# A graph attention layer on eight cores: order of loads, row buffers, roots and tables in the projection stage

## The chip, the cores and the metric

The kernel runs on the eight cores of one Trainium2 chip. Each core computes 1024 of the 8192 output rows and makes all the node features it needs for itself; the cores exchange nothing. A run's time is the device time of the slowest core, in microseconds (us). The time of a kernel is the median of its runs.

## What is computed

```python
h = jnp.maximum(_layernorm(x, axis=-1), 0.0)          # x: 8192 x 256
hh = (h @ W.T).reshape(n, 8, 32)
s_src = jnp.einsum('nhd,hd->nh', hh, a_src)
s_dst = jnp.einsum('nhd,hd->nh', hh, a_dst)
attn = s_src[:, None, :] + s_dst[None, :, :] + adj[:, :, None] * We[:, 0] + be
attn = jnp.where((adj > 0)[:, :, None], attn, -jnp.inf)
attn = softmax(leaky_relu(attn, 0.2), axis=1)
out = x + jnp.einsum('ijh,jhd->ihd', attn, hh).reshape(n, 256) + h @ Wr.T + br
```

There are 8 heads of 32 columns, `adj` is 8192 x 8192 with few entries above zero, and all values are 32-bit floats.

## The kernel before

The nodes are rolled so that a core's own 1024 rows are tiles 0 to 7 of 64 tiles of 128 nodes. The program is written by hand, one instruction stream for each engine, with semaphores between them; within a stream the order is fixed.

**Projection stage.** All of x (8 MB) is loaded into the tile `xs`, in the parts that `XPARTS` lists, on SP's queue, with the columns of a (`acol`), We (`w_all`), be and br between the first parts. ScalarE's (ACT's) own queue carries W, W transposed and Wr transposed. For each tile t VectorE (DVE) makes the statistics (`stat`, `aggregate`; for tiles past the eighth they run `AHEAD` tiles early), GpSimd (POOL) makes the reciprocal roots for a group of tiles (`root`, groups in `ROOTS`), ACT normalises (`normal`), TensorE (PE) transposes (`flip_x`), ACT copies back (`flipped`) and PE multiplies by W and by the two products of W and a (`project`, L1222), for the eight own tiles by Wr too (L1230). DVE keeps the logits (`rest`, L911) and, for own tiles, adds the residual that POOL prepared (`with_residual`, L582). ACT makes weights from the logits (`weight`, L736), and DVE multiplies the projected rows by them (`weigh`, L932) into a buffer `hs` of two batches of four tiles; SP stores each batch to DRAM (`store_table`). `weight` waits until the batch stored two batches ago has left its buffer, and `project` can be five tiles ahead of `weigh` (`PROJ_RING`).

Each 16 tiles are a quarter: POOL combines their logits (`quarter`), PE turns them (`turn_quarter`), DVE copies (`keep_quarter`), POOL splits them in three bfloat16 parts (`split`) and SP stores them. DVE takes the largest and smallest logits of a quarter (`quarter_ends`) and fills six tiles `sel` (`fill_sel`, L947, from tile `SEL_AT` on).

**Attention.** The 8192 nodes by 256 rows of one block are cut into 12 units of 4 or 6 tiles; four blocks make 48 units. SP loads a unit's part of adj (`load_raw`, two buffers), POOL makes two tables from it (`tables`, four steps, L562 to L576: five operations of one 128 x 1024 or 128 x 1536 tensor or more). Tables of units 0 and 1 are made between the projection's steps, at the tiles of `TABLE_STEPS`; from unit 2 on after the last quarter. For each unit and head ACT and DVE put adj into a PSUM tile (`inject`, `inject_last`), PE adds the node terms (`row`, L1291), DVE takes the larger of it and zero plus a table (`score`, L1036), ACT takes exp (L777) and PE accumulates numerators and denominators with rows loaded from the store (`chunk`, L1318, L1315; `load_pair`, eight buffers). The order of all 384 scores is `ORDER`, with `slot` giving places.

**Handover.** When all rows are weighed, PE clears its banks, runs warming products on zeros (`keep_warm`, L1255) and turns the ranges (`ends`, L1270); DVE finds their tops (`top_ends`), and after the first score it takes back the spread ranges (`spread_ends`), after the second it finds the shift of the exp (`find_shift`). The first exp waits for that shift.

## Time and profile before

| | us |
|---|---|
| median of 3 runs | 796.07 (795.84 to 797.86) |
| the profiled execution | 800.29 |
| its span, slowest core (6) | 798.5 |
| spans of the eight cores | 785.3 to 798.5 |

| engine, slowest core | busy us | share |
|---|---|---|
| PE | 739.7 | 93% |
| DVE | 696.7 | 87% |
| ACT | 638.9 | 80% |
| POOL | 616.3 | 77% |

Each instruction of an engine has a row with its start, its length, its line and, where the engine stood idle before it, how long and what released it. DMA transfers have the time from their issue to their landing. The windows give, for a stretch, the busy time of each engine, the clock that TensorE was granted (1.00 is 2.4 GHz, 0.50 is 1.2 GHz), the share of the 16 DMA engines that was busy, and what they moved.

### The profile page before, as it was taken

How to read it: one execution, taken by the hardware profiler on the slowest of the kernel's cores; microseconds unless marked ns; L12 is line 12 of the kernel's file. 1: busy time of each engine (PE TensorE's matmuls, PEld its weight loads, DVE VectorE, ACT ScalarE, POOL GpSimd, SP SyncE). 2: the span in 40 equal slices, each digit the busy share in tenths (PEclk: the TensorE clock that was granted, in tenths of full speed). 3: DMA queues.
4: the chain of work that ended last, by engine and by line, in shares of the span. 5: the costliest groups of instructions: out<-in, count | busy, mean ns of one | idle time of the engine just before them, and what ended most of it. 6: DMA issues, size and time to landing. Idle time of an engine off the chain costs nothing.

```text
span 798.5 us, 24616 instructions; the slowest of 8 cores (785.3 to 798.5 us)
## 1 busy us (share of the span) xinstructions
PE 739.7 (93%) x10767; PEld 327.3 (41%) x10767; DVE 696.7 (87%) x784; ACT 638.9 (80%) x602; POOL 616.3 (77%) x438
## 2 busy tenths in 40 slices
PE   3879888989999999999999999999999999999995
PEld 1757663323444333334443333344433333444332
DVE  2657964969999999999999999999999999999991
ACT  1346662969999888899998888999988889999881
POOL 3426891799998779999987799999877999998600
PEclk9989998989999999999999999999999999999998
DMA  6976376323433343334333443444334434433210
GB/s 173 297 160 143 111 186 141 91 84 108 122 120 88 97 137 113 113 117 139 121 96 89 132 118 113 117 137 122 96 90 134 116 112 114 142 118 97 64 29 18
DMA packets 102795, 94.13 MB, mean 118 GB/s; under 512 B 15896, under 2 KB 101912, under 8 KB 102680
## 3 DMA queue, kind: packets, MB, share of 16 engines
q1 hardware_dynamic: 101864, 91.70, 40.6%
q8 instruction: 86, 1.41, 0.8%
q10 hardware_dynamic: 816, 0.79, 0.3%
q14 instruction: 29, 0.24, 0.1%
HBM read 80.77 MB, written 11.70 MB: 116 GB/s over the span
## 4 chain that ended last, share of the span: by engine, by line
PE 58%; DVE 26%; DMA 6%; POOL 4%; issue 3%; ACT 2%; SPq 1%; DVEq 0%; ACTq 0%; POOLq 0%
DVE ps L1036 21%; PE den_bank L1315 21%; PE num_bank L1318 20%; PE v L1291 11%; PE v L1222 3%; DMA table_dram<-stage 3%; DMA ps<-in_L_gnn_br_dram 2%; ACT v L771 1%; DVE v L1048 1%; POOL tbl L573 1%; DVE stage L932 1%; PE den_bank L1230 1%; DMA raw<-in_adj_dram 1%; PE v L1195 1%; DVE sel L947 1%
## 5 line engine op out<-in xcount | busy, mean ns | idle before, releaser
L1036 DVE SCALAR_TENSOR_TENSOR ps<-v,tbl 128x1536 f32<-128x1536 f32 (+2 forms) x389 | 581.9, 1555 | 26.3 <-PE v L1291 21.7
L777 ACT ACTIVATE ps<-ps,shift 128x1536 f32<-128x1536 f32 (+1 forms) x384 | 537.0, 1429 | 60.7 <-DVE ps L1036 43.3
L1318 PE MATMUL num_bank<-ps,table 128*32 128x256 f32 x4096 | 262.8, 386 | 0.0
L1315 PE MATMUL den_bank<-ps,table 128*2 128x256 f32 x4096 | 255.5, 379 | 0.0
L1291 PE MATMUL v<-drow,sel 27*128 27x256 bf16 x2048 | 152.1, 274 | 17.4 <-ACT v L771 12.9
L1318 PEld LDWEIGHTS num_bank<-ps,table 128*32 128x32 f32 x4096 | 114.5, 110 | 96.9 <-issue 41.1
L573 POOL TENSOR_TENSOR tbl<-pen,raw 128x1536 f32<-128x1536 f32 (+1 forms) x48 | 150.0, 3125 | 3.8
L576 POOL TENSOR_TENSOR tbl<-tbl,pen 128x1536 f32<-128x1536 f32 (+1 forms) x48 | 149.8, 3121 | 3.6
L1315 PEld LDWEIGHTS den_bank<-ps,table 128*2 128x2 f32 x4096 | 88.1, 84 | 111.2 <-issue 38.6
L1291 PEld LDWEIGHTS v<-drow,sel 27*128 27x128 bf16 x2048 | 44.1, 92 | 181.4 <-issue 90.1
L570 POOL TENSOR_SCALAR tbl<-raw 128x1536 f32<-128x1536 f32 (+1 forms) x48 | 63.9, 1330 | 45.9 <-DVE ps L1036 43.3
L562 POOL TENSOR_SCALAR pen<-raw 128x1536 f32<-128x1536 f32 (+1 forms) x48 | 63.6, 1326 | 8.8 <-POOL tbl L576 6.1
L1222 PE MATMUL v<-ps 128*128 128x280 f32 x204 | 60.0, 419 | 10.3 <-ACT ps L725 5.4
L564 POOL TENSOR_SCALAR pen<-pen 128x1536 f32<-128x1536 f32 (+1 forms) x48 | 63.9, 1332 | 4.0
L566 POOL TENSOR_SCALAR pen<-pen 128x1536 f32<-128x1536 f32 (+1 forms) x48 | 63.9, 1332 | 4.0
L771 ACT ACTIVATE v<-raw 128x1024 f32<-128x1024 f32 (+2 forms) x48 | 43.1, 898 | 16.5 <-DVE ps L1036 11.9
L718 ACT ACTIVATE ps<-ps 128x256 f32<-128x256 f32 x64 | 37.8, 591 | 22.9 <-POOL ps L593 22.9
L1222 PEld LDWEIGHTS v<-ps 128*128 128x128 f32 x204 | 36.2, 198 | 17.9 <-ACT ps L725 6.6
L725 ACT ACTIVATE ps<-v 128x256 f32<-128x256 f32 x64 | 24.2, 378 | 22.7 <-PE v L1195 22.4
L1195 PE MATMUL v<-eye,ps 128*128 128x128 f32 x128 | 25.7, 284 | 16.0 <-issue 9.8
L1048 DVE TENSOR_SCALAR v<-raw 128x512 f32<-128x512 f32 x46 | 32.0, 695 | 5.0
L853 DVE BATCH_NORM_STATS2 ps<-ps 128x6 f32<-128x256 f32 x64 | 26.2, 416 | 3.7 <-DMA ps<-in_x_dram 3.7
(131 smaller groups left out, 255.1 us busy)
## 6 DMA issues: line engine op xcount, KB each, us to landing
table<-table_dram SPq DMA_DIRECT2D x128, 268.0 KB, 3.4
raw<-in_adj_dram SPq DMA_DIRECT2D x32, 768.0 KB, 4.9
table_dram<-stage SPq DMA_DIRECT2D x16, 536.0 KB, 5.9
raw<-in_adj_dram SPq DMA_DIRECT2D x16, 512.0 KB, 3.9
ps<-in_x_dram SPq DMA_DIRECT2D x3, 2048.0 KB, 21.9
sel<-col_dram SPq DMA_DIRECT2D x256, 6.0 KB
ps<-in_x_dram SPq DMA_DIRECT2D x1, 1024.0 KB, 16.1
resid_dram<-ps SPq DMA_DIRECT2D x1, 1024.0 KB, 10.4
```

The source lines that it names most:

```text
L562: gp.tensor_scalar(pens, here, NEAR, 0.0, ALU.min, ALU.max).then_inc(pen_step, 1)
L564: gp.tensor_scalar(pens, pens, BIG, 1.0 / NEAR, ALU.mult, ALU.mult).then_inc(pen_step, 1)
L566: gp.tensor_scalar(pens, pens, -BIG, 1.0, ALU.add, ALU.mult).then_inc(pen_step, 1)
L570: gp.tensor_scalar(up, here, -(1.0 + KAPPA), 0.0, ALU.mult, ALU.add).then_inc(pen_step, 1)
L573: gp.tensor_tensor(down, pens, here, ALU.add).then_inc(pen_step, 1)
L576: gp.tensor_tensor(up, up, pens, ALU.add).then_inc(tables_ready, 1)
L777: nc.scalar.activation(here, here, ACT.Exp, bias=shift[:, m:m + 1], scale=scales[m]).then_inc(p_ready, 1)
L1036: ins = v.scalar_tensor_tensor(ps[:, u % 2, m, lo:hi], V[u % 2][:, lo:hi], 0.0, tbl[:, u % TBL_RING, bass.ds(which[m], 1), lo:hi].rearrang ...
L1222: ins = mm(projA[t % PROJ_RING][:, 0:C + LG], hnT[:, t % 4, c, :], wall[:, c, 0:C + LG], start=(c == 0), stop=(c == CK - 1))
L1291: ins = mm(V[u % 2][:, a * IB:(a + 1) * IB], sel[rows, s, r, m, :], drow[rows, ib, :], start=False, stop=False, skip_group_check=True)
L1315: ins = mm(DEN[g * D:g * D + 2, :], table[:, s, j, C + 3 * g + part:C + 3 * g + part + 2], p, start=False, stop=False, skip_group_check=True)
L1318: ins = mm(NUM[part][g * D:(g + 1) * D, :], table[:, s, j, m * D:(m + 1) * D], p, start=False, stop=False, skip_group_check=True)
```

## The change

- x comes in parts of four tiles (the first two of two). Nine parts, 32 tiles, are issued at once; each later part is issued behind the store of one batch of rows. We comes right behind the first part, br behind the third, be behind the fifth, and the two columns of a go to the head of ACT's queue.
- Of the chain on w, DVE makes `w_low` and `w_kap` ahead of the product of W and a, the rest behind the statistics of tiles 4 to 7.
- Roots are made for eight tiles at a time past the eighth tile, and statistics run up to 18 tiles early (`stats_until`).
- `hs` has four batches; the two new ones lie in the last four pair buffers, whose first loads come when all rows are stored.
- POOL makes the tables of unit 2 in the stage as well, from a copy of its adj that SP loads, once the residual rows are stored, into the place of those rows. The steps of units 0 and 1 are earlier. DVE waits for the third tables ahead of score (1, 5), whose place they overlap.
- `fill_sel` runs at tiles 12, 15, 18, 21, 24 and 27.
- The last quarter's ends are taken in two pieces (12 tiles, then 4). Two warming products instead of eight; the ranges are turned and spread ahead of the first score, the shift is found after the first score, and the last quarter is turned after the second row and kept after the second score.
- The adj of unit 3 is loaded ahead of the store of the last quarter.

```diff
...
-XPARTS = [(0, 2), (2, 8), (8, 16), (16, 32), (32, 48), (48, 64)]
-ROOTS = [(0, 2), (2, 8)] + [(t, t + 4) for t in range(8, T, 4)]
-AHEAD = 12
-TABLE_STEPS = {26: (0, 0), 28: (0, 1), 30: (0, 2), 34: (0, 3), 38: (1, 0), 42: (1, 1), 46: (1, 2), 50: (1, 3)}
-SEL_AT = 32
+HS_RING = 4
+XPARTS = [(0, 2), (2, 4)] + [(t, t + 4) for t in range(4, T, 4)]
+XFIRST = 9
+ROOTS = [(0, 2), (2, 4), (4, 8)] + [(t, t + 8) for t in range(8, T, 8)]
+TABLE_STEPS = {13: (0, 0), 15: (0, 1), 18: (0, 2), 20: (0, 3), 23: (1, 0), 26: (1, 1), 28: (1, 2), 31: (1, 3),
+               35: (2, 0), 39: (2, 1), 41: (2, 2), 44: (2, 3)}
+SEL_AT = 12
...
+def stats_until(t):
+
+    return min(T, 8 + 2 * (t + 1) if t < OT else t + 18)
...
-        hs = stage[:, 0:2 * BT * HX].rearrange("p (b t c) -> p b t c", b=2, t=BT)
+        hs = [stage[:, k * BT * HX:(k + 1) * BT * HX].rearrange("p (t c) -> p t c", t=BT) for k in range(2)]
+        hs += [table[:, k:k + 2].rearrange("p s t c -> p (s t) c") for k in (PAIR_RING - 4, PAIR_RING - 2)]
...
+        third_adj = rs[:, OT - SIZES[2]:, :].rearrange("p s c -> p (s c)")
...
-            sp.dma_start(acol[:, :, 0], a_dst.rearrange("(o g) d -> (g d) o", o=CK),
-                         allow_slow_non_contiguous=True).then_inc(a_here, 16)
-            sp.dma_start(acol[:, :, 1], a_src.rearrange("(o g) d -> (g d) o", o=CK),
-                         allow_slow_non_contiguous=True).then_inc(a_here, 16)
+            sp.dma_start(w_all[:, :], We.rearrange("h a -> a h").partition_broadcast(P)).then_inc(small_here, 16)
             load_x(1)
-            sp.dma_start(w_all[:, :], We.rearrange("h a -> a h").partition_broadcast(P)).then_inc(small_here, 16)
-            sp.dma_start(be_all[:, :], be.partition_broadcast(P)).then_inc(small_here, 16)
-            sp.dma_start(br_all[:, :], br.partition_broadcast(P)).then_inc(small_here, 16)
-            for n in range(2, len(XPARTS)):
+            load_x(2)
+            sp.dma_start(br_all[:, :], br.partition_broadcast(P)).then_inc(br_here, 16)
+            load_x(3)
+            load_x(4)
+            sp.dma_start(be_all[:, :], be.partition_broadcast(P)).then_inc(be_here, 16)
+            for n in range(5, XFIRST):
                 load_x(n)
...
                 if b:
                     store_table(b - 1)
-                if b in (2, 4):
-                    load_raw(b // 2 - 1)
+                    if XFIRST + b - 1 < len(XPARTS):
+                        load_x(XFIRST + b - 1)
+                if b in (1, 3):
+                    load_raw(b // 2)
+                if b == 6:
+                    sp.wait_ge(rs_stored, 16)
+                    first = first_tile(2) * P
+                    sp.dma_start(third_adj.rearrange("p (n i) -> p n i", i=IB),
+                                 adj_t[first:first + SIZES[2] * P, 0:IB].rearrange("(n p) i -> p n i", p=P))\
+                      .then_inc(third_here, 16)
...
             store_table(NB - 1)
             load_raw(2)
+            load_raw(3)
+            for k in range(HS_RING):
+                sp.wait_ge(hs_stored[k], 16 * (NB // HS_RING))
+            for n in range(PAIR_RING - 4, PAIR_RING):
+                load_pair(n)
             store_quarter(NQ - 1)
...
-                if b >= 2 and i == 0:
-                    act.wait_ge(hs_stored[b % 2], 16 * (b // 2))
+                if b >= HS_RING and i == 0:
+                    act.wait_ge(hs_stored[b % HS_RING], 16 * (b // HS_RING))
...
+                if t == T - 2:
+                    quarter_ends(NQ - 1, T - QT, T - 4)
             weigh(T // 2 - 1)
-            quarter_ends(NQ - 1)
+            quarter_ends(NQ, T - 4, T)
...
                 if (u, m) == (0, 0):
                     top_ends()
+                    spread_ends()
                     dve.wait_ge(rs_stored, 16)
+                if (u, m) == (1, 5):
+                    dve.wait_ge(tables_ready, 3)
...
                 if k == 0:
-                    spread_ends()
+                    find_shift()
                 if k == 1:
-                    find_shift()
-                if k == 3:
                     keep_quarter(NQ - 1)
...
-            keep_warm(2 * WARM)
+            keep_warm(2)
             pe.wait_ge(smax_ready, 1)
             pe.wait_ge(quarter_kept, NQ - 1)
             nc.tensor.transpose(turn_bank[0:4 * H, 0:P], ends[:, :], eye[:, :]).then_inc(range_turned, 1)
+            pe.wait_ge(range_topped, 1)
+            mm(turn_bank[:, 2 * P:2 * P + 4 * H], tops_row[0:4 * H, :], eye[0:4 * H, 0:4 * H],
+               start=True, stop=True).then_inc(range_back, 1)
...
```

## Rows read from the trace of the kernel before

**Rows 1.** The cores: span and mean granted clock of the slowest.

```profile
core 6: 798.5 us, clock 0.983
```

**Rows 2.** The scoring line on core 6: min/median/max ns, first and last start.

```profile
L1036 DVE SCALAR_TENSOR_TENSOR ps<-v,tbl x389: 680/1748/1759, 133.6 to 779.4; 128x1536 f32<-128x1536 f32 x128, 128x1024 f32<-128x1024 f32 x62, 128x512 f32<-128x512 f32 x5
```

**Rows 3.** Timeline, core 6, the start: start us, busy us, engine, line, [idle before].

```profile
17.40 0.17 DVE L879 TENSOR_SCALAR w_neg<-ps 128x8 int32<-128x8 f32 x1 [8.69 <-DMA ps<-in_L_gnn_br_dram]
21.00 2.07 PE L1222 MATMUL num_bank<-ps 128*128 128x280 f32 x4
...
21.10 0.40 DVE L853 BATCH_NORM_STATS2 ps<-ps 128x6 f32<-128x256 f32 x1
...
24.13 0.18 DVE L911 COPY logits<-num_bank 128x24 f32<-128x24 f32 x1 [1.25 <-PE den_bank L1230]
...
28.26 0.18 DVE L911 COPY logits<-v 128x24 f32<-128x24 f32 x1 [2.02 <-PE den_bank L1230]
```

**Rows 4.** DMA issues: queue, count, KB each, median us to landing.

```profile
table_dram<-stage SPq DMA_DIRECT2D x16, 536.0 KB, 5.9
raw<-in_adj_dram SPq DMA_DIRECT2D x16, 512.0 KB, 3.9
...
ps<-in_L_gnn_W_t_dram ACTq DMA_DIRECT2D x1, 256.0 KB, 7.0
...
ps<-in_L_gnn_a_src_dram SPq DMA_DIRECT2D x1, 1.0 KB, 6.7
```

**Rows 5.** Timeline, core 6, around tile 8.

```profile
40.42 0.18 DVE L911 COPY logits<-v 128x24 f32<-128x24 f32 x1 [0.80 <-PE den_bank L1230]
...
41.61 1.11 PE L1222 MATMUL v<-ps 128*128 128x280 f32 x4
...
42.77 1.11 PE L1222 MATMUL num_bank<-ps 128*128 128x280 f32 x4
```

**Rows 6.** Waits to 140 us: engine, line, releaser, us in total, times, longest.

```profile
ACT stage L736 <- DMA table_dram<-stage: 12.9, 7, 4.3
```

**Rows 7.** Windows: us, busy PE, PEld, DVE, ACT, POOL, clock, DMA share, GB/s.

```profile
30.00:40.00 10.00, 10.00 (x51) 8.33 (x50) 6.47 (x24) 4.56 (x12) 3.97 (x8) 1.00 1.01 299
40.00:50.00 10.00, 8.47 (x43) 6.45 (x42) 6.82 (x28) 5.89 (x17) 2.43 (x6) 1.00 1.01 216
...
160.00:180.00 20.00, 16.64 (x228) 6.06 (x228) 13.79 (x11) 12.98 (x11) 19.20 (x10) 0.83 0.25 78
```

**Rows 8.** POOL's groups, 20 to 128 us: busy us, mean ns, idle before.

```profile
L589 POOL TENSOR_TENSOR ps<-ps,halves 128x4 f32<-128x4 f32 x14 | 14.3, 1020 | 1.2
...
L573 POOL TENSOR_TENSOR tbl<-pen,raw 128x1536 f32<-128x1536 f32 x1 | 3.5, 3452 | 0.0
...
L609 POOL TENSOR_TENSOR over<-q_t,w_over 128x128 f32<-128x128 f32 x4 | 1.8, 455 | 0.0
...
L564 POOL TENSOR_SCALAR pen<-pen 128x1536 f32<-128x1536 f32 x1 | 1.5, 1480 | 0.1
...
L589 POOL TENSOR_TENSOR ps<-ps,halves 128x6 f32<-128x6 f32 x1 | 1.3, 1341 | 0.1
```

**Rows 9.** Timeline, core 6: two fills of sel.

```profile
84.11 0.66 DVE L947 CAST sel<-step_pick 128x1024 bf16<-128x1024 f32 x1
...
88.27 2.04 DVE L947 CAST sel<-step_pick 128x1024 bf16<-128x1024 f32 x1
```

**Rows 10.** Timeline, core 6: handover and first units.

```profile
126.69 1.08 DVE L932 TENSOR_TENSOR stage<-v,stage 128x256 f32<-128x256 f32 x3
...
129.59 3.33 PE L1255 MATMUL num_bank<-zeros 128*128 128x512 bf16 x8
...
133.65 1.29 DVE L1036 SCALAR_TENSOR_TENSOR ps<-v,tbl 128x512 f32<-128x512 f32 x2
...
140.00 5.74 ACT L777 ACTIVATE ps<-ps,shift 128x1024 f32<-128x1024 f32 x5 [8.19 <-DVE shift L1017]
...
168.76 4.55 DVE L1036 SCALAR_TENSOR_TENSOR ps<-v,tbl 128x1536 f32<-128x1536 f32 x3 [2.70 <-POOL tbl L576]
```

More of the change, by code:

```diff
@@ L297, in gat_layer @@
         proj_done = sem("proj_done")
-        hs_stored = [sem(f"hs_stored{k}") for k in range(2)]
+        hs_stored = [sem(f"hs_stored{k}") for k in range(HS_RING)]
         rs_stored = sem("rs_stored")
@@ L460, in _ @@
                     sp.wait_ge(drow_ones, 1)
-                    for k in range(2):
-                        sp.wait_ge(hs_stored[k], 48)
+                    for k in range(HS_RING):
+                        sp.wait_ge(hs_stored[k], 16)
                 if 0 <= first < 3:
@@ L471, in _ @@
                     load_sel(first - 3)
-                    for n in range(PAIR_RING):
+                    for n in range(PAIR_RING - 4):
                         if min(PAIRS[n][0], SEL_RING - 1) == first - 3:
@@ L476, in _ @@
             load_raw(2)
+            load_raw(3)
+            for k in range(HS_RING):
+                sp.wait_ge(hs_stored[k], 16 * (NB // HS_RING))
+            for n in range(PAIR_RING - 4, PAIR_RING):
+                load_pair(n)
             store_quarter(NQ - 1)
[L478 to L479 removed]
             sp.wait_ge(rs_stored, 16)
@@ L494, in _ @@
             load_resid(0)
-            due = [(slot(u - 2, 0) + 1, load_raw, u) for u in range(3, NU)]
+            due = [(slot(u - 2, 0) + 1, load_raw, u) for u in range(4, NU)]
             due += [(slot(u - SEL_RING, H - 1) + 1, load_sel, u) for u in range(SEL_RING, NU)]
@@ L547, in _ @@
             gp.memset(unit_col[:, 1:2], 0.0).then_inc(unit_ready, 1)
-            gp.memset(hs[:, :, :, :], 0.0).then_inc(hs_zero, 1)
+            for k in range(HS_RING):
+                gp.memset(hs[k][:, :, C:].rearrange("p t (g x) -> p t g x", x=3)[:, :, :, 1:2], 0.0).then_inc(hs_zero, 1)
             gp.wait_ge(eye_zero, 1)
@@ L674, in finish @@
                     gp.tensor_tensor(last, last, resid[:, :, G * D:], ALU.add).then_inc(result_ready, 1)
-            for u in range(2, NU):
+            for u in range(3, NU):
                 for step in range(4):
@@ L949, in _ @@
             which = []
-            for t in range(*ROOTS[1]):
-                stat(t)
-                if t > ROOTS[1][0]:
-                    aggregate(t - 1)
-            aggregate(ROOTS[1][1] - 1)
             ahead = OT
@@ L959, in _ @@
                     weigh((t - 3) // 2)
-                for s in range(ahead, min(t + AHEAD, T)):
+                for s in range(ahead, stats_until(t)):
                     stat(s)
-                for s in range(ahead, min(t + AHEAD, T)):
+                for s in range(ahead, stats_until(t)):
                     aggregate(s)
-                ahead = min(t + AHEAD, T)
-                if 0 <= t - SEL_AT < 2 * SEL_RING:
-                    fill_sel(*divmod(t - SEL_AT, 2))
+                ahead = stats_until(t)
+                if t >= SEL_AT and (t - SEL_AT) % 3 == 0 and (t - SEL_AT) // 3 < 2 * SEL_RING:
+                    fill_sel(*divmod((t - SEL_AT) // 3, 2))
                 if t >= 0 and t % 3 == 2 and len(which) < H:
```

119 lines of the change are left out of this document (69 added, 50 removed).

## The prediction, made before the changed kernel was run

> **What bounds the kernel now.** I read the views in this order. First the cores: all eight run the same program, and the slowest, core 6, spans 798.5 us [rows 1]; the execution took 800.29 us, 1.8 more. Then the scoring line: its first instruction starts at 133.6 and its last at 779.4 [rows 2], so the kernel is 133.6 us of preparation, 645.8 of scoring and 19.1 of finishing. The change touches the first part and the first 40 us of the second. Then the timeline of the start: DVE stands 8.69 us for the broadcast of br, which lies behind a megabyte of x in SP's queue, so the first projection begins at 21.0; tile 0 is taken at 24.13 and tile 1, whose root comes late, at 28.26 [rows 3]. From there the eight own tiles go by at (40.42 - 28.26) / 6 = 2.03 us, and later tiles at 42.77 - 41.61 = 1.16 us, PE's own pace [rows 3, 5]. At that pace the last projection (tile 63) would begin at 42.77 + 53 x 1.16 = 104.3, end at 105.4, and the last weighing at about 107.1; it ends at 126.69 + 1.08 = 127.8 [rows 5, 10]. So 20.7 us of the stage are stalls. The waits name the largest: ACT waits 12.9 us in seven times for a row store to leave its buffer, the longest 4.3 [rows 6]; the store stands behind the rest of x, as the windows show: from 30 to 50 us the queues are full (share 1.01), at 299 GB/s while x is read and 216 once stores come [rows 7]. The last view is the handover: eight warming products, the first exp 6.35 us after the first score, and at 168.76 DVE waiting 2.70 us for POOL's fourth table [rows 10].
>
> **Start.** We now follows the first part of x, br the third, and the two columns of a go to ACT's queue ahead of W; the chain of small operations on w is cut to the two that the product needs. What it may cost: W waits for the columns. Before, the first of W's transposed copies landed 7.0 us after its issue and a_src 6.7 after its own [rows 4]; the cost lies between nothing and the whole 6.7, and I take 2.5, since both columns together are a 1 KB affair each that shared the engines with x. That puts W_t at about 11, and the first projection at 11.7 (9 to 16). DVE then still does four statistics (0.40 each [rows 3], 1.6) and the rest of the chain on w (3.6 us in all before, from 17.40 to 21.00 [rows 3], of which 2.6 remain). So tile 0 is taken at 16.4, not 24.13; tile 1, with its own root early, at 17.9, not 28.26; tile 7 at 17.9 + 6 x 2.03 = 30.1. I add 0.8 for the root of tiles 8 to 15, which POOL now does in one piece ahead of the sixth residual, and 1.5 because the first product of the stage took 2.07 us where later ones take 1.11 [rows 3, 5]: PE will be at its lower level again. Tile 7 at 32.4 against 40.42: **-8 us** (-12 to -4).
>
> **The stage from tile 8 on.** Removed: with four row buffers, and a store ahead of the late parts of x, the seven waits. A store may now take 16 tiles, 16 x 1.16 = 18.6 us, where it took 5.9 in the middle [rows 4]. Of the 20.7 us I count 10 to these waits (the two worst and the half-speed products after them make 8 of it). Kept: the three turns of a quarter, where DVE waits for PE and PE then for DVE's weighing, about 4 us; the six fills of sel; some late roots. Three things are added.
>
> POOL does the third unit's tables in the stage. What counts is the stretch from split 0, which starts when PE has turned the first quarter after tile 22, to quarter 1, for which PE waits after tile 38. POOL's list there: split 0 2.8 and the products of quarter 1 2.1 (five operations each, estimates from 0.46 for a product of 128 columns [rows 8]; the split's are twice as wide); two roots of eight, each about 2.5 (the power takes 1.02 for four columns and 1.34 for six, so about 1.65 for eight, and three small steps [rows 8]); the second unit's tables, 4 x 1.48 + 2 x 3.45 = 12.8 [rows 8]. That is 22.7 us, against 16 x 1.16 + 1 = 19.6 of PE: PE stands about 3.5 us there (0 to 6). Behind the waiting product are all later tiles, and DVE stands at the same quarter. The third unit's tables follow that turn and have 16 tiles of their own.
>
> The six fills now lie among table steps. A fill took 0.66 us in one place and 2.04 in another, when POOL ran a long addition of two tensors [rows 9]. Bounds: 1.4 us less to 6 x 1.4 more; I take 1 more, as the ring of five banks hides a late DVE for some tiles. The Trainium skill (SBUF — State Buffer, Who interferes with whom) says that a DVE copy in a two-port mode and a GpSimd operation lock each other out for a whole instruction; by it every fill beside a table step pays, and the sum would be 8 us higher. The trace shows both lengths, so the rule holds here in part.
>
> SP's queue now carries, for eight batches, a store and then a part of x, and the part isn't issued before the batch is weighed. Per batch 549 KB at 216 GB/s and 524 KB at 299 [rows 7] are 2.5 + 1.75 = 4.3 us, against 4 x 1.16 = 4.64. Residual rows, three loads of adj and the first quarter add 4.9 + 6.1 + 1.5 = 12.5. All of it, 46.8 us, must go by between tile 5 (about 28) and tile 43, whose statistics need the last part (about 80): 51 us. It fits with 4 us to spare; at 216 throughout it needs 54.7. Each part has a lead of ten tiles, 11.6 us. I take nothing (0 to 8).
>
> So 20.7 becomes 10.5 of stalls: 4 turns, 1 fills, 2 roots, 3.5 POOL. **-10.2 us** (-16 to 0).
>
> **Handover.** The last reduction covers four tiles, six of eight warming products go (3.33 / 8 = 0.42 each, 2.5 us [rows 10]), but the spread of the ranges, a trip DVE to PE to DVE, now lies ahead of the first score, about 1.3. First score 4.7 us after the last weighing, not 133.65 - 127.8 = 5.9: **-1.2** (-2.5 to +1). The shift is then found after one score, so exp starts some 3 us after it, not 6.35; DVE, which goes on scoring meanwhile, gains 1.5 of it (0 to 3).
>
> **First units.** The third unit's tables are there, its load went to a place of its own, and the fourth's adj is loaded before the last quarter is stored, so POOL starts the fourth about 7 us after the first score and has it 13.3 later (4 x 1.48 + 2 x 3.45 and pauses); it is needed 27 us after. The stall goes: DVE was busy 13.79 of the 20 us from 160 to 180 [rows 7], and I take 5.5 of the 6.2 idle as won, since it is never wholly without pauses. What is late next: nothing on POOL until unit 5. What is queued behind the new waits: on SP four pair loads and the last quarter's store behind the wait for unit 1's injection and the row stores, needed some 15 us later; on DVE one score behind the third table, long done. **Both: -7** (-9 to -2).
>
> **Sum.** 800.29 - 8 - 10.2 - 1.2 - 7 = 773.9, so **774**. Against the median, 796.07, this is less of a gain, 22 us: what varies between runs and cores is the start and those waits, which go. The forecast is made as a time, not as a ratio.
>
> **Rivals.** (1) *SP's queue sets the pace*: stores slow the reads, parts land after their statistics are due, DVE waits and with it all tiles. 54.7 instead of 46.8, and the pauses of the queue: +7, 781. For it the share of 1.01, against it the lead of ten tiles. (2) *POOL sets the pace*: quarter 1 and a root late as well, fills at 2 us: +6, 780. (3) *The stage runs clean*: roots and turns in the shadow, W early: 765. (4) *Slower than before*: store and part come one after another, each with its full time to landing. The nearest rows are 5.9 for a store and 3.9 for a 512 KB load [rows 4]: 9.8 per batch, 78 us for eight, the last part lands at 106.7, not by 80, 27 us late: 801. It is slower than before from about 9.5 us a batch. Against it: at 30 to 40 us transfers of one queue ran together at 299 GB/s [rows 7]. The Trainium skill (DMA: Bandwidth & Descriptors, Bandwidth) asks for transfers of 1 MiB or more, with some 2 us fixed for each, which speaks against parts of 512 KB; no run here yet shows such parts of x. (5) *The start gains nothing*: W behind the columns lands at 15; 778, within the forecast's bounds.
>
> **Chances.** Forecast with (5) 0.57 (its own range 768 to 780), (1) 0.16, (2) 0.11, (3) 0.10, (4) 0.06. About 0.3% is what a measurement of this kernel can tell from no change; (4) gives slower 0.05, the upper tails of (1), (2) and (4) within that 0.02, faster 0.93. The range goes from (3)'s 764 to 787, the bounds of (1) and (2) together; outside lie (4) and the tails.
>
> **What would show it.** First projection near 12 and tile 7 near 32; no wait of ACT for a row store; a PE pause at the second quarter's turn with POOL as releaser; no DVE wait for x; the last weighing near 109; first exp about 3 us after the first score; no wait of DVE for POOL's table. The prediction is wrong if DVE waits for parts of x, or W lands past 16.

## The result, and the profile after

The changed kernel took **786.93 us** (median of four runs, 786.75 to 789.76) where the kernel before took 795.96 beside it: a ratio of 0.989, interval 0.9867 to 0.9913. It is faster by 9 us; 22 were forecast (774). A second comparison gave 789.36 against 794.76, 0.9939 (0.9914 to 0.9963), that is 5 us; the two intervals just miss each other, so the gain is known only as 5 to 9 us.

The slowest core of the profiled execution (786.99 us) is core 6 again. Cores view and the scoring line of core 6, answering to [rows 1, 2]:

```profile
core 6: 783.9 us, clock 0.990
```

```profile
L1079 DVE SCALAR_TENSOR_TENSOR ps<-v,tbl x389: 680/1746/1759, 125.0 to 764.7; 128x1536 f32<-128x1536 f32 x128, 128x1024 f32<-128x1024 f32 x62, 128x512 f32<-128x512 f32 x5
```

Timeline of core 6 at the start, answering to [rows 3, 5]; L953 takes a tile's logits, the row at 37.76 is tile 7:

```profile
14.33 0.69 PE L1236 MATMUL v<-eye,ps 128*128 128x128 f32 x2 [3.71 <-DMA ps<-in_L_gnn_W_t_dram]
...
14.81 2.07 PE L1263 MATMUL num_bank<-ps 128*128 128x280 f32 x4
...
18.01 2.08 PE L1271 MATMUL den_bank<-ps 128*128 128x256 f32 x4 [1.12 <-DMA ps<-in_L_gnn_Wr_t_dram]
...
20.12 0.18 DVE L953 COPY logits<-num_bank 128x24 f32<-128x24 f32 x1 [5.72 <-PE den_bank L1271]
...
20.30 2.08 PE L1263 MATMUL v<-ps 128*128 128x280 f32 x4
...
22.17 1.68 PE L1271 MATMUL den_bank<-ps 128*128 128x256 f32 x4
...
23.91 1.11 PE L1263 MATMUL v<-ps 128*128 128x280 f32 x4
...
37.76 0.18 DVE L953 COPY logits<-v 128x24 f32<-128x24 f32 x1 [0.35 <-PE den_bank L1271]
```

DMA issues of core 6, answering to [rows 4]:

```profile
ps<-in_x_dram SPq DMA_DIRECT2D x15, 512.0 KB, 9.9
table_dram<-stage SPq DMA_DIRECT2D x8, 536.0 KB, 4.6
table_dram<-table SPq DMA_DIRECT2D x8, 536.0 KB, 6.7
...
ps<-in_L_gnn_W_dram ACTq DMA_DIRECT2D x1, 256.0 KB, 6.9
ps<-in_L_gnn_W_t_dram ACTq DMA_DIRECT2D x1, 256.0 KB, 12.0
ps<-in_L_gnn_Wr_t_dram ACTq DMA_DIRECT2D x1, 256.0 KB, 15.1
```

W transposed needed 12.0 us from issue to landing, not 7.0, and Wr transposed 15.1: the first projection comes at 14.81, the first product with Wr at 18.01, tile 0 at 20.12 and tile 7 at 37.76.

Waits of core 6 from 34 to 122 us (of those in [rows 6] none is left; x was on time on this core):

```profile
PE v L1263 <- DVE stage L974: 6.2, 5, 3.3
...
PE den_bank L1282 <- POOL q_step L641: 3.7, 1, 3.7
```

Timeline of core 6: fills of sel (L989) beside POOL's work, answering to [rows 9]:

```profile
55.61 2.34 POOL L600 TENSOR_TENSOR tbl<-pen,raw 128x1024 f32<-128x1024 f32 x1
...
56.05 2.45 DVE L989 CAST sel<-step_pick 128x1024 bf16<-128x1024 f32 x1
58.03 2.68 POOL L603 TENSOR_TENSOR tbl<-tbl,pen 128x1024 f32<-128x1024 f32 x1
...
59.07 1.18 PE L1263 MATMUL v<-ps 128*128 128x280 f32 x4 [3.35 <-DVE stage L974]
```

```profile
65.80 1.90 POOL L616 TENSOR_TENSOR ps<-ps,halves 128x8 f32<-128x8 f32 x1
...
67.00 0.66 DVE L989 CAST sel<-step_pick 128x1024 bf16<-128x1024 f32 x1
```

The fill of 2.45 us ends 0.55 after the addition beside which it began (55.61 + 2.34 = 57.95), and PE then stands 3.35 us. Beside the power of a root it takes 0.66.

Windows of core 6, answering to [rows 7] (columns there), and the timeline of the handover, answering to [rows 10]:

```profile
80.00:90.00 10.00, 5.84 (x22) 3.92 (x21) 3.77 (x17) 3.00 (x9) 9.38 (x13) 0.75 0.84 216
90.00:100.00 10.00, 10.00 (x48) 7.87 (x47) 7.81 (x32) 7.26 (x20) 9.14 (x11) 0.91 0.40 94
160.00:180.00 20.00, 19.50 (x329) 7.55 (x322) 19.19 (x14) 18.02 (x15) 19.20 (x10) 1.00 0.39 116
```

```profile
120.08 1.07 DVE L974 TENSOR_TENSOR table<-v,table 128x256 f32<-128x256 f32 x3
...
124.97 1.29 DVE L1079 SCALAR_TENSOR_TENSOR ps<-v,tbl 128x512 f32<-128x512 f32 x2 [0.22 <-PE v L1335]
...
127.77 1.15 ACT L809 ACTIVATE ps<-ps,shift 128x1024 f32<-128x1024 f32 x1 [2.65 <-DVE shift L1057]
```

PE waited 3.7 us for POOL at the turn of the second quarter, ran at 1.2 GHz for some products behind it (granted clock 0.75 over this window), and is 58% busy from 80 to 90 us. From 160 to 180 DVE is now busy 19.19 of 20, not 13.79.

**Where the time went.** The first two lines of this table are the mean over the eight cores of the two profiled executions, each stretch from the starts of a tile's copy of logits ("T7" is tile 7), the end of the last weighing and the first and last score in the timelines; the other lines are the experiments below. Each line's stretches are those of one execution: in kernels with the same start T0 lies anywhere from 16.8 to 18.2 and T7 from 33.3 to 35.2, so smaller differences in these two columns tell nothing. The mean span is that of the eight cores over the timed executions of the kernel; it usually varies less from run to run than the slowest core's, so it tells small differences apart. The ratio is that of times, to the kernel before in the same comparison, with its 95% interval. Executions in which the cores of a die ran slower at a lower granted clock are left out of mean spans and ratios, and stay in the medians.

| kernel | T0 | T7 | T7–22 | T22–38 | T38–54 | T54–first score | scores | mean span | ratio |
|---|---|---|---|---|---|---|---|---|---|
| before | 22.4 | 39.3 | 23.5 | 25.2 | 21.0 | 19.0 | 643.6 | 787.3–788.0 | 1 |
| changed | 17.8 | 34.7 | 26.6 | 24.4 | 21.0 | 15.5 | 639.1 | 781.5, 781.9 | 0.989 (0.987–0.991), 0.994 (0.991–0.996) |
| a on SP | 16.4 | 33.0 | 27.4 | 24.5 | 21.4 | 15.5 | 639.9 | 780.3 | 0.989 (0.986–0.991) |
| x held | 15.9 | 32.3 | 27.5 | 24.5 | 21.1 | 15.5 | 639.4 | 779.6 | 0.990 (0.987–0.993) |
| fills early | 16.7 | 33.9 | 23.4 | 24.1 | 21.1 | 15.5 | 639.1 | 777.2 | 0.988 (0.985–0.991) |
| q1 first | 16.8 | 33.3 | 27.2 | 20.9 | 21.8 | 15.5 | 639.2 | 778.3 | 0.990 (0.987–0.992) |
| two buffers | 17.0 | 33.5 | 29.3 | 27.3 | 19.3 | 15.6 | 638.9 | 783.5 | 0.996 (0.994–0.999) |
| unit 3 later | 17.0 | 33.8 | 27.2 | 24.5 | 20.9 | 15.5 | 638.9 | 781.8 | 0.995 (0.993–0.998) |
| unit 3 raw | 18.2 | 35.2 | 27.5 | 24.4 | 21.3 | 15.5 | 639.9 | 781.9 | 0.992 (0.990–0.995) |
| late ranges | 17.5 | 34.1 | 27.1 | 24.5 | 21.5 | 15.9 | 639.2 | 782.0 | 0.996 (0.994–0.998) |
| late both | 16.9 | 33.5 | 27.1 | 24.5 | 21.1 | 15.9 | 641.7 | 784.4 | 0.998 (0.996–1.000) |
| late three | 17.9 | 34.5 | 27.4 | 24.5 | 21.3 | 15.9 | 643.2 | 785.6 | 1.000 (0.997–1.002) |
| fills and x | 17.4 | 34.7 | 21.5 | 25.2 | 21.1 | 15.5 | 639.8 | 777.4 | 0.989 (0.985–0.992) |
| fills, x, q1 | 17.5 | 34.7 | 21.6 | 21.4 | 21.5 | 15.5 | 638.7 | 773.6 | 0.984 (0.981–0.987) |
| best | 15.8 | 33.2 | 21.5 | 22.4 | 20.0 | 15.5 | 638.7 | 771.8 | 0.981 (0.979–0.984) |
| best, quiet fills | 16.1 | 32.4 | 21.4 | 23.1 | 22.0 | 15.5 | 639.4 | 773.3 | 0.984 (0.982–0.986) |
| best, two buffers | 15.8 | 33.0 | 30.3 | 20.7 | 19.2 | 15.8 | 639.1 | 779.4 | 0.992 (0.989–0.995) |
| best, steps later | 15.6 | 32.8 | 21.5 | 20.7 | 19.8 | 15.5 | 638.6 | 768.3 | 0.978 (0.976–0.979) |

The change won 4.6 us up to tile 7, 3.4 from tile 54 to the first score and 4.5 in the scores; from tile 7 to tile 54, where the forecast had its largest term, it lost 2.3 (69.7 to 72.0). (The profiled execution of before was a long one: its cores' mean span is 791.1, against 787.3 to 788.0 in the timed ones, so some 3 of these 10 us are that execution's.) At PE's own pace of 1.16 us tiles 7 to 22 would take 17.4 and the next two stretches 18.6 each.

### The profile page after: what moved, and what is told of

It is laid out like the page before. It is cut to its first block, busy times and chain, and to the rows that moved or that the text cites. A ratio compares the mean times of both kernels' runs of the same rounds, so it can differ in the third digit from the quotient of the medians.

```text
span 783.3 us, 24594 instructions; the slowest of 8 cores (775.9 to 783.9 us)
## 1 busy us (share of the span) xinstructions
PE 734.7 (94%) x10761; PEld 327.2 (42%) x10761; DVE 695.4 (89%) x786; ACT 639.6 (82%) x602; POOL 608.9 (78%) x417
## 4 chain that ended last, share of the span: by engine, by line
PE 61%; DVE 27%; issue 4%; POOL 3%; DMA 2%; ACT 2%; DVEq 1%; ACTq 0%; POOLq 0%
PE den_bank L1359 22%; DVE ps L1079 21%; PE num_bank L1362 21%; PE v L1335 11%; PE v L1263 3%; DMA ps<-in_L_gnn_Wr_t_dram 2%; ACT v L803 2%; DVE v L1091 1%; DVE ps L885 1%; PE v L1236 1%; PE num_bank L1263 1%; PE den_bank L1271 1%; POOL ps L616 1%; PE v L1374 1%; DVE sel L989 1%
## 5 line engine op out<-in xcount | busy, mean ns | idle before, releaser
L1335 PE MATMUL v<-drow,sel 27*128 27x256 bf16 x2048 | 152.2, 273 | 15.9 <-ACT v L803 12.8
L600 POOL TENSOR_TENSOR tbl<-pen,raw 128x1536 f32<-128x1536 f32 (+1 forms) x47 | 147.5, 3139 | 3.7
L803 ACT ACTIVATE v<-raw 128x1024 f32<-128x1024 f32 (+2 forms) x48 | 43.1, 898 | 16.6 <-DVE ps L1079 12.7
L757 ACT ACTIVATE ps<-v 128x256 f32<-128x256 f32 x64 | 24.4, 381 | 36.2 <-PE v L1236 36.1
```

The source lines that it names most:

```text
L600: gp.tensor_tensor(down, pens, here, ALU.add).then_inc(pen_step, 1)
L1335: ins = mm(V[u % 2][:, a * IB:(a + 1) * IB], sel[rows, s, r, m, :], drow[rows, ib, :], start=False, stop=False, skip_group_check=True)
```

## Experiments

All start from the changed kernel. The comment in each cut of code has the name of the run; the table has the same names in plain words ("a on SP", "x held", "two buffers" for ring2, "unit 3" for the third unit).

### Why W came late

```diff
# a_on_sp: the two loads of acol go from ACT's queue to SP's, behind load_x(0)
# x_held
             sp.dma_start(br_all[:, :], ...).then_inc(br_here, 16)
+            sp.wait_ge(wr_here, 16)
             load_x(3)
```

> The changed kernel with one thing put back: the two columns of a go through SP's queue behind the first part of x, as in the kernel before, and no longer ahead of W on ACT's queue. In the changed kernel core 6 got W_t at 14.3 us (12 us after its issue) and Wr_t at 18.0, and tile 7 was taken at 37.8. Theory A, the columns (256 pieces of four bytes each) hold up what stands behind them in ACT's queue: W_t then lands some 7 us after its issue, at 8 to 9, the first projection starts at 11.5 to 12.5 (now it waits for the columns and the product with W instead), the first product with Wr follows it without a pause, tile 7 is taken at 33 to 34.5, and the time is 783 to 784, 3 us under the changed kernel's 786.9. Theory B, the parts of x that now start at 0.7 to 8 us take the DMA engines from W: W_t lands at 13 or later all the same, the first projection is not earlier, and the time stays at 786 to 788 or more, because We and the later parts of x stand behind the columns too.

> The changed kernel with one wait more: SP holds the parts of x from the fourth on (tiles 8 and up) until Wr_t has landed; tiles 0 to 7 are asked for as before. Theory B (parts of x take the DMA engines from W): W_t lands at 8 to 10 and Wr_t right behind it, the first projection starts at 11 to 12, the first product with Wr has no wait, tile 7 is taken at 33 to 34, the time is 783 to 784. Theory A (the columns in the same queue hold W up): W_t lands at 12 or later as in the changed kernel, the first projection stays at 13 to 15 on core 6, and the parts of x come later on top, so tile 0 or the root of tiles 8 to 15 waits: 787 to 790.

DMA issues of core 6, first with a on SP, then with x held:

```profile
ps<-in_L_gnn_W_dram ACTq DMA_DIRECT2D x1, 256.0 KB, 4.7
ps<-in_L_gnn_W_t_dram ACTq DMA_DIRECT2D x1, 256.0 KB, 5.1
ps<-in_L_gnn_Wr_t_dram ACTq DMA_DIRECT2D x1, 256.0 KB, 6.5
```

```profile
ps<-in_L_gnn_W_dram ACTq DMA_DIRECT2D x1, 256.0 KB, 7.3
ps<-in_L_gnn_W_t_dram ACTq DMA_DIRECT2D x1, 256.0 KB, 8.3
ps<-in_L_gnn_Wr_t_dram ACTq DMA_DIRECT2D x1, 256.0 KB, 9.1
```

On the mean core W, W_t and Wr_t land 4.7, 6.2 and 7.3 us after their issue in the kernel before, 7.2, 9.6 and 12.7 in the changed one, 4.8, 5.1 and 6.9 with a on SP, and 7.1, 8.9 and 9.6 with x held. With the columns gone from their queue all three are back near the times of the kernel before, though the parts of x start only 1 to 2 us later: the columns cost what stands behind them 2.4, 4.5 and 5.8 us. Holding x gives back 0.1, 0.7 and 3.1. So theory A holds for all three loads, and theory B only on top of it, for the last: of Wr_t's 5.8 us some 3 need both, the columns ahead and the parts of x beside.

Neither edit brings the first projection much forward (12.6 and 12.0 on the mean core, 12.6 changed). With a on SP W_t is there at 6.3, but the second part of x, now behind the columns in SP's queue, lands at 10.3 on the mean core, not at 8.1, and DVE waits for it ahead of the operations on w that the projection needs (timeline of core 6 with a on SP):

```profile
10.08 0.75 DVE L885 BATCH_NORM_STATS2 ps<-ps 128x6 f32<-128x256 f32 x2 [2.29 <-DMA ps<-in_x_dram]
```

Both edits end the pause before Wr: tile 0 comes 1.3 and 1.9 earlier in these executions (1.3 is within the spread from one to another), the mean span is 1.4 and 2.1 shorter. The times, 785.29 and 785.91 us, miss the 783 to 784 that either theory wanted and are at the edge of what the comparisons tell.

### What the stage paid

```diff
# fills_early
-                if t >= SEL_AT and (t - SEL_AT) % 3 == 0 and (t - SEL_AT) // 3 < 2 * SEL_RING:
-                    fill_sel(*divmod((t - SEL_AT) // 3, 2))
+                if 1 <= t <= 2 * SEL_RING:
+                    fill_sel(*divmod(t - 1, 2))
# q1_first, in TABLE_STEPS
-... 31: (1, 3),
+... 33: (1, 3),
```

> The changed kernel with the six fills of sel moved to tiles 1 to 6, one behind each. There a tile takes 2.03 us and DVE is busy 6.1 of 10 us; in the stage proper a tile of 1.16 us holds 1.07 us of DVE work (0.17 copy, 0.42 statistics, 0.18 aggregate, 0.41 weighing, and the ranges), and the six fills are 6.2 us of DVE there, one of them 2.45 beside POOL's addition of two tensors. Theory C (DVE has next to nothing to spare in the stage, so a fill is paid in full and later work cannot win it back): the stretch from tile 7 to the last weighing shrinks from 83.4 to 78 to 80 us, tile 7 moves by at most 0.5, the time is 782 to 784. Rival (the five banks hide the fills of 0.66 us, only the stall of 3.35 us behind the long one goes, and POOL's list before the second quarter takes most of that): 81.5 to 83, the time is 785 to 787.

> The changed kernel with the fourth table step of the second unit (3.45 us of POOL) two tiles later, so that POOL makes the second quarter's products ahead of it. Theory D (POOL's list ahead of the second quarter sets that turn, and the pause of 3.7 us costs another 2 at half clock behind it): the turn of quarter 1 waits under 1 us for POOL, the granted clock stays at 1.00 from 80 to 100 us, the stretch from tile 7 to the last weighing is 77.5 to 79.5 us instead of 83.4, the time is 782 to 783.5. Rival (a turn has a pause of its own of about 1 us, DVE's ranges and the third unit's tables come up next, and POOL is then late for a root): 81.5 to 83 us, the time is 785 to 787.

Waits of core 6 from 34 to 122 us, fills early, then q1 first:

```profile
DVE ps L885 <- DMA ps<-in_x_dram: 10.4, 5, 2.7
...
PE den_bank L1282 <- POOL q_step L641: 1.1, 1, 1.1
```

```profile
PE den_bank L1282 <- POOL q_step L641: 0.6, 2, 0.3
```

The fills were 3.2 us of tiles 7 to 22 (26.6 to 23.4) and 4.5 of the mean span (781.7, the mean of the two values, to 777.2; time 784.31): in the stage they are paid, as theory C said, though it wanted 782 to 784. With them gone the next wait is at once there: DVE waits for parts of x, 10.4 us on core 6 and 0.5 to 8.0 on six others. In the changed kernel it did so on cores 1 and 3 alone (5.7 and 7.4 us). The fourth table step was 3.5 us of tiles 22 to 38 and 3.4 of the mean span, and the granted clock stays at 1.00 from 80 to 100 us, as theory D said. But from tile 7 to the last weighing only 2.1 us are won (83.7 to 81.6 on the mean core), since a root comes late next (ACT waits up to 2.7 us for it), and the time, 785.9, is the one that the rival gave; the slowest core was one whose W came late (tile 0 at 19.8 on core 0).

```diff
# fills_x: fills early, and
-XFIRST = 9
+XFIRST = 13
# fills_x_q1: this and q1_first
```

> The fills of sel at tiles 1 to 6 (as in the run of that edit alone), and with it 13 instead of 9 parts of x asked for at the start, so that four fewer stand behind row stores in SP's queue. With the fills moved alone, DVE waited for parts of x in the stage on six of eight cores, 10.4 us in five times on core 6, and tiles 7 to 22 took 23.4 us on the mean core where PE's own pace would give 17.4. Theory E (the order in SP's queue makes the parts late; between 20 and 34 us the DMA engines are only 0.37 to 0.47 busy, so four more parts fit there): no DVE wait for x before 75 us, tiles 7 to 22 in 19.5 to 21, the last weighing at 111 to 112.5 on the mean core (114.2 with the fills moved alone), the time is 780 to 782. Rival 1 (the engines themselves are full, share 1.0 and more from 39 to 51 us, and the row stores and adj take what the parts leave): waits of the same size for other parts or for adj, the time stays at 784. Rival 2 (POOL's list before the second quarter takes all that is won): 7 to 22 is shorter, but PE waits 4 to 6 us for POOL at that turn: 782 to 784.

> As the run before (fills at tiles 1 to 6, 13 parts of x at the start), and the second unit's fourth table step two tiles later, behind the second quarter's products. If the three waits are the three places where the forecast's gain went, their sums add up: on the mean core of the changed kernel 3.2 us for the fills (tiles 7 to 22: 26.6 against 23.4), 3 to 4 for the late parts, 3.5 for POOL at the second quarter (tiles 22 to 38: 24.4 against 20.9): last weighing at 107 to 109 instead of 118.4, the time is 776 to 778, which would leave the start alone short of the forecast of 774. If they cover one another (one wait takes the place of the other): last weighing at 111 or later, the time is 780 to 783.

Waits of core 6 from 34 to 122 us with the fills early and 13 parts of x at the start:

```profile
PE den_bank L1282 <- POOL q_step L641: 4.4, 1, 4.4
```

No wait for x is left on any core, and tiles 7 to 22 take 21.5, not 23.4; so the order in SP's queue had made the parts late. But the mean span stays at 777.4 (785.68 us): POOL's list ahead of the second quarter, for which PE now waits 4.1 to 6.0, takes back 1.1 of these 1.9 us (tiles 22 to 38), and tile 7 was 0.8 later in this execution. That is rival 2 of this expectation. With that step moved as well the sums add up only in part: last weighing at 111.0 on the mean core, where the full sum would be 107 to 109 (118.4 in the changed kernel), mean span 773.6 (781.89 us).

### What the four row buffers were worth

```diff
# ring2, best_ring2
-HS_RING = 4
+HS_RING = 2
...
-                        sp.wait_ge(hs_stored[k], 16)
+                        sp.wait_ge(hs_stored[k], 48)
```

> The changed kernel with two row buffers instead of four; the parts of x stay where the change put them, behind the stores. It measures the step of the prediction that counted 10 us to the waits for row stores. That step's reading: ACT waits for stores again, 7 to 11 us on a core, the stretch from tile 7 to the last weighing grows by 8 to 10 us over the changed kernel's mean of 83.7 and the time is 795 to 797. Rival (those waits ran beside the quarter's turns, the roots and POOL's tables, so taking them away only uncovered what lay under them: with four buffers the mean core gained nothing from tile 7 to tile 38, 48.7 us before and 51.0 after): ACT waits as much, but the stretch grows by 2 to 5 us only, and the time is 789 to 792.

> The version before it with two row buffers instead of four. In the changed kernel two buffers cost 2.0 us on the mean core (783.5 against 781.5), where the prediction priced them at 10. Theory H, the waits for row stores were covered there by fills, late parts of x and POOL at the second quarter: with these gone the two buffers are felt in full, ACT waits 8 us and more, mean span 8 to 10 longer than the version with four (779 to 781), the time is 785 to 788. Rival: with most parts of x already ahead of the stores, a store lands in some 5 us and never keeps a buffer: 0 to 2 longer, 777 to 780.

Waits from 34 to 122 us with two buffers, core 6 of the changed kernel, then core 0 of best:

```profile
ACT stage L768 <- DMA table_dram<-stage: 15.1, 5, 6.7
```

```profile
ACT stage L768 <- DMA table_dram<-stage: 15.1, 7, 7.1
```

ACT waits 9.4 to 15.5 us on every core, and yet the mean span is only 1.8 us longer (791.91 us). In the version called best (below), where the fills, the late parts and most of POOL's list no longer stand in the same stretch, ACT waits as long (8.2 to 15.7), and the two buffers cost 7.6 (788.95 us). So the waits for row stores were covered to a large part, as theory H said; its 8 to 10 is nearly met. The contrast is smaller in the profiled executions, where the stretch from tile 7 to the last weighing grows by 4.0 and by 6.6 us on the mean core, and the mean span of best with two buffers varied from 777.2 to 781.5.

### What won the first units

```diff
# unit3_later: unit 2's four steps leave TABLE_STEPS; after the last split
-            for u in range(3, NU):
+            for u in range(2, NU):
# unit3_raw: this, no load of third_adj, tables(2) reads raw
# late_ranges: the handover of the kernel before (eight warming products, spread_ends
# behind the first score, find_shift behind the second, keep_quarter behind the fourth)
# late_both: late_ranges and unit3_raw
# late_three: late_both, and load_raw(3) behind the last quarter's store again
```

> The changed kernel with the third unit's tables made behind the stage again, as in the kernel before; its adj is still loaded where the change put it. The prediction priced these tables at 5.5 of the 7 us won in the first units; measured from the first to the last score the mean core won 4.5 (643.6 to 639.1). The prediction's reading: that stretch goes back to 643 to 645 us, DVE waits 2 to 3 us for POOL's table around 40 us behind the first score, the stage is as long as in the changed kernel (83 to 84 us from tile 7), the time is 791 to 793. Rival (POOL, free of 14 us of tables, makes its roots and the later quarters earlier, so part of it is given back in the stage): the stage is 2 us shorter, the time 788 to 790.

> The third unit's tables behind the stage and, in addition, its adj in the old place, which comes free only when the first unit's has been injected. With the tables alone put back behind the stage, the stretch from the first to the last score stayed at 638.9 us on the mean core (changed kernel 639.1, kernel before 643.6). Theory F: what wins the first units is the place of its own for the third unit's adj, since POOL can then start at the end of the stage, and not that the tables are made in it; the stretch is 642.5 to 644.5 here, POOL sits idle for adj at the handover and DVE waits 2 to 3 us for a table, the mean span is 4 us longer than with the tables alone put back: 785 to 786. Rival G: it is the earlier exp (the ranges are spread ahead of the first score) that wins the 4.5 us; the stretch stays at 639 to 640 and no wait for a table shows.

> The changed kernel with the handover of the kernel before: eight warming products, the ranges spread behind the first score, the shift found behind the second and the last quarter kept behind the fourth. Theory G (the earlier exp won the first units' 4.5 us): the stretch from the first to the last score is 642.5 to 644 us on the mean core instead of 639.1, the first score comes 4.5 to 6 us after the last weighing instead of 3.8, the mean span is 785 to 787 instead of 781.9. Theory F (the tables and their adj made it): the stretch stays at 639 to 640.5, only the handover itself is longer, mean span 783 to 784.

> The same with the third unit's tables behind the stage and their adj in the old place as well. If each covers the other (exp comes late, and meanwhile POOL catches up, or the other way round): the stretch is 644 or more while the run with the late ranges alone stays under 642. If G alone holds: the same stretch as with the late ranges alone, within 0.7 us. If the two add: 0.8 longer than that (that much the tables with their adj cost with the early ranges).

> The changed kernel with all three differences at the start of the scores put back: the ranges spread late, the third unit's tables behind the stage from adj in the old place, and the fourth unit's adj asked for behind the last quarter's store. If these three together made the 4.5 us and each is hidden by the others: the stretch from the first to the last score is 643 to 644 us on the mean core, DVE waits some 3 us for POOL's table, and POOL waits for adj. If the load of the fourth unit's adj doesn't matter: 641.7 as with two of them, and the last 1.9 us stay open.

Waits of core 6 from 118 to 200 us, both put back:

```profile
DVE ps L1068 <- POOL tbl L593: 2.6, 2, 2.2
```

One or the other alone does next to nothing to the scores (638.9, 639.9 and 639.2 against 639.1; times 790.6, 788.3 and 790.36). Both together cost 2.6 us of the scores (641.7, where 644 was expected of full cover; time 791.38) and bring DVE's wait for POOL's table. All three cost 4.1 (643.2, against 643.6 in the kernel before), and then the time is 792.91, a ratio of 0.9996 (0.9974 to 1.0019): in time no difference from the kernel before can be measured, though the mean span is still 2.4 shorter (785.6 against 788.0 beside it). Theories F and G are both wrong as single causes. The edits cover one another: as long as exp starts early, POOL's tables may come late, and the other way round. Making the third tables in the stage, some 9 us of POOL there, adds nothing once their adj has its own place.

### The versions that beat both

```diff
# best: fills_early, XFIRST = 13, (1, 3) at 33, x_held, unit3_later
# best_quiet: best with the fills at tiles 38 to 43
# best_steps: best with
-... 28: (1, 2), 33: (1, 3)}
+... 33: (1, 2), 35: (1, 3)}
```

> The changed kernel as it is, beside the runs of this call, since the spread of start and slowest core is of the size of what is compared. Expected: 786 to 788 us, a mean span over the cores of 781 to 782, a ratio of 0.987 to 0.992.

> What the runs so far point to, together: fills of sel at tiles 1 to 6, 13 parts of x at the start with those from the fourth held until Wr_t has landed, the second unit's fourth table step behind the second quarter, the third unit's tables behind the stage with their adj in its own place. Without the last and without holding x: mean span 773.6, 781.6 us; there POOL's tables of the third unit made the root of tiles 48 to 55 late (PE stood 1.60 us for it at 86.8 on core 1) and W still came late on three cores. If the pieces add: 1.6 for the root, 1.5 to 2 for W on the mean core and 1 more on the slowest: mean span 770 to 771, last weighing 107 to 108.5, the time is 776 to 778. If the third unit's tables are missed in the first units now that the stage is shorter: the stretch of the scores grows by 2 or more, the time is 779 to 781.

> The version called best with the six fills of sel at tiles 38 to 43, in the stage proper but where POOL makes no tables. Theory (work: DVE has 1.07 of 1.16 us a tile, so 6 x 0.66 = 4.0 us are paid nearly in full): each fill lasts 0.66 us, tiles 38 to 54 take 3 to 4 us longer than in best (20.0 on the mean core), mean span 774.8 to 775.8. Rival (the wait beside POOL: a fill costs only where POOL holds it up, and the five banks hide the rest): tiles 38 to 54 take 0 to 1 longer, mean span 771.8 to 772.8.

> The version called best with the second unit's third table step, too, behind the second quarter. In best PE still waits 0.8 to 3.3 us for POOL at that turn on seven of eight cores, 1.7 on the mean core, and is at half clock for some products behind it. If POOL's list is what is left: no wait over 0.5 us there, tiles 22 to 38 in 20.3 to 20.9 (22.35 in best), mean span 770 to 770.5, the time 776.5 to 777.5. Rival (the row stores, for which ACT waited up to 2.8 us on core 1, and the root behind them come next): 21.5 or more, no change in the time.

The changed kernel beside best: 789.36 us, as above, mean span 781.9. Best: 778.52, mean span 771.8, slightly over the 770 to 771 expected; POOL is still waited for at the second quarter. Waits of core 7 from 34 to 122 us, best:

```profile
PE den_bank L1282 <- POOL q_step L641: 3.3, 1, 3.3
```

With the third table step behind that quarter too, no core waits over 0.3 us there, tiles 22 to 38 take 20.7, and the time is **774.89 us, 0.9775 (0.9755 to 0.9794)**, mean span 768.3, better than the expected 770.

With the fills at tiles 38 to 43 (timeline of core 0, four of six fills and POOL beside them):

```profile
73.21 3.43 POOL L603 TENSOR_TENSOR tbl<-tbl,pen 128x1536 f32<-128x1536 f32 x1
...
75.95 1.25 DVE L989 CAST sel<-step_pick 128x1024 bf16<-128x1024 f32 x1
...
78.29 0.43 POOL L656 TENSOR_TENSOR q_mid<-q_mid,q_split 128x128 f32<-128x128 f32 x1
...
78.41 0.85 DVE L989 CAST sel<-step_pick 128x1024 bf16<-128x1024 f32 x1
...
78.78 0.63 POOL L658 CAST q_split<-q_mid 128x128 bf16<-128x128 f32 x1
...
82.16 0.66 DVE L989 CAST sel<-step_pick 128x1024 bf16<-128x1024 f32 x1
...
83.38 0.66 DVE L989 CAST sel<-step_pick 128x1024 bf16<-128x1024 f32 x1
```

the mean span is 1.5 longer than best (779.86 us), between theory and rival: of the 4.7 us of fills on this core a third is paid, though one fill still met an addition. Among POOL's tables, in the changed kernel, the same six fills cost 4.5.

## Why the prediction was right and wrong

On core 6, forecast against measured:

| step | forecast | core 6 | mean core |
|---|---|---|---|
| start, to tile 7 | -8 | -2.7 | -4.6 |
| tile 7 to last weighing | -10.2 | -4.0 (87.4 to 83.4) | +0.7 |
| handover | -1.2 | -2.1 | -1.8 |
| scores | -7 | -6.1 (645.8 to 639.7) | -4.5 |
| outside the span | 0 | +1.3 | |

**Right**: the sign; no wait of ACT for row stores; PE's pause at the second quarter with POOL as releaser, 3.5 forecast, 3.7 measured (POOL's list took 24.1 us, from 62.16 on, for the 22.7 counted); the first exp 2.8 us after the first score, 3 forecast; no wait for POOL's table in the first units. Rival 4 (store and part one after another) did not come: parts of 512 KB beside stores went at 219 GB/s from 40 to 50 us, where the kernel before moved 216 with larger ones.

**Start.** "W waits for the columns" was put at 2.5 us. On the mean core W lost just that against the kernel before (4.7 to 7.2), but W_t, on which the sum rests, lost 3.4 and was issued 1.0 later, and Wr_t, which the first tile also needs and which the sum leaves out, lost 5.4. On core 6 tile 0 came at 20.1, not 16.4. Which core is hit changes: core 0 took tile 0 at 15.9 in this execution, as forecast, and at 19.9 in the profiled one of the second comparison, where core 6 took it at 16.1; the time is that of the slowest.

From tile 0 to tile 7 the mean core takes 16.9 us before and after. In the kernel before tile 1 came 4.1 us behind tile 0 on core 6 because of its root, as the prediction had read it:

```profile
25.23 0.60 ACT L718 ACTIVATE ps<-ps 128x256 f32<-128x256 f32 x1 [16.09 <-POOL ps L593]
```

With its root early tile 1 still comes 3.8 us behind tile 0, since its products run at half speed, 2.08 and 1.68 us (timeline of the start, 20.30 and 22.17) where the next tile's take 1.11 (23.91) and 1.03. The prediction had put 1.5 us to that lower level; the first four products are 3.6 us longer than at the higher one. The root of tiles 8 to 15, ahead of the sixth residual, then held PE on core 6 for 1.2, where 0.8 was forecast.

**Stage.** This is the step that failed: "Of the 20.7 us I count 10 to these waits", with all 10 taken off. The waits for row stores lay over others. Taking them away uncovered the fills (1 forecast, 4.5 of the mean span measured) and the late parts of x (rival 1, at nothing in the forecast: on two cores as it stood and on seven when the fills were gone; that DVE waits for parts of x was the prediction's own sign of being wrong). POOL's list came as priced (3.5 forecast, 3.4 measured). Putting the waits back cost 1.8 in the changed kernel and 7.6 where less else was late, which is near the 10 counted. The mechanism held, the subtraction did not: a wait's length is its price only if the next engine is not late as well.

The sum slipped, too. 20.7 less 10 leaves 10.7 us of stalls, and with the 1 and the 3.5 that come on top 15.2: a gain of 5.5, and a time of 778.6. The list in the prediction (4, 1, 2 and 3.5) comes to 10.5, so another 4.7 us of the old stalls went to nothing without a reason. At the same pace of PE core 6 has 16.7 us of stalls after the change (83.4 less 66.7). That 15.2 would have been so near is luck: the waits were worth much less than 10 here and the fills and parts of x more than 1, and on the mean core the stretch gained nothing.

For the fills the prediction had the reason at hand. The Trainium skill (SBUF — State Buffer, Who interferes with whom) says that a DVE copy in a two-port mode and GpSimd hold the shared ports for a whole instruction, so the one that comes second waits. The trace agrees beside additions: 2.45 us beside one begun 0.44 earlier, and POOL's next addition, begun under the fill, takes 2.68 where it takes 2.36 alone (the same step with the fills early). It differs beside the power of a root, where a fill begun 1.20 us into the power takes its 0.66. The prediction's sum of 8 us more was too high for this, since only one or two of six fills meet a long instruction (on core 6 all six take 6.24 us, 2.3 over 6 x 0.66). But the 1 that it took was too low: on core 0 of the changed kernel DVE is busy for 1.14 to 1.16 us of each tile in the stretches with fills (tiles 10 to 16 and 22 to 30), 0.96 to 0.98 of it with other work, and next to PE's 1.16 a tile a late fill can hardly be won back.

**Handover and first units.** Their sum came out on core 6 (8.2 and 8.2); on the mean core it was 6.3. The shares inside it were not right: 5.5 had been put to the third tables, and the third tables with their adj or the early exp, either alone, win all but a little of what both win (638.9 to 639.9 of scores against 641.7 without both).

**Open.** The device time stands 1.8 to 1.9 us above the slowest span in every execution of the kernel before and 2.0 to 4.9 above it in those with the change, so part of what the spans win doesn't reach the time; no run tells why. Nor does one tell why W comes late on some cores of an execution and not on others. In the fastest version a root still stops ACT for 1.7 to 2.6 us on four cores and a row store for up to 3.2 on four; what that costs stays open.

## What to carry to other kernels

Before counting a wait as won, ask for each engine of that stretch how much work it has for one tile against the pace: waits of several engines over the same tiles don't add, and the one removed shows only what lies under it. Price every transfer that the first product needs, not the first of a queue alone. And put DVE's copies where POOL runs no long instruction and DVE has time to spare, here among the own tiles. With more of x asked for at the start but behind W's loads, and a few table steps moved as well, that took 13 us off the mean span, twice what the change itself did.

## What the runs showed of the hardware that was not expected

- Two loads of 1 KB in pieces of four bytes, ahead in a queue, delay a 256 KB load behind them by 2.4 us and the next by 4.5 (4.8 to 7.2 and 5.1 to 9.6 on the mean core); the third loses 5.8 (6.9 to 12.7), of which 3.1 go when loads of x on the other queue are held back.
- A fill that meets POOL's operations of 128 columns is longer, too (0.85 beside 0.43 and 0.63, 0.66 alone), and the second of them with it (0.63 for 0.29); beside the power of a root neither is held up much (0.66, and 1.90 for 1.65).
